# Pairing samples in the Z products of a DLRM interaction kernel

## The chip, the cores and the metric

The kernel runs on one NeuronCore of a Trainium2 chip. The metric is the device time of one execution in microseconds (us), as the median of several runs. A profile of one execution shows what each engine did: TensorE (PE for its matmuls, PEld for its weight loads), VectorE (DVE), ScalarE (ACT), GpSimd (POOL) and SyncE (SP), whose queue issues most DMAs.

## The reference

The batch has 2048 samples. Each sample has 26 embedding rows of 64 numbers, gathered from 26 tables, and a dense row of 256 numbers. With the sample index b:

```
x = layer_norm(dense_t @ Wd.T, gd, bd)                      # [b, 128]
y = layer_norm(einsum('bnd,ed->bne', sparse_t, Ws), gs, bs) # [b, 26, 128]
y = layer_norm(einsum('bne,pn->bep', y, Wsi), gsi, bsi)     # [b, 128, 32]
T = concatenate([x[:, None, :], swapaxes(y, 1, 2)], axis=1) # [b, 33, 128]
Z = einsum('bnd,bmd->bnm', T, T)                            # [b, 33, 33]
out = layer_norm(Z[:, TRIL_I, TRIL_J] @ Wl.T, gl, bl)       # 528 pairs, 512 out, 384 used
h = concatenate([out[:, :384], dense_t], axis=1)
h = relu(h @ W_top1 + b_top1); h = relu(h @ W_top2 + b_top2); y = h @ W_top3
```

The change is in Z, the products of all pairs of a sample's 33 feature vectors, and in how they are stored and read back.

## The kernel before, in words

**Tiling.** The 2048 samples are 16 batches (NB) of 128. A batch is four units (UB, index j from 0 to 3) of 32 samples (SU = 4 groups of 8: SQ, GU). All engines run the same body for batch i and unit j, written out by hand in order. The stages of a unit are staggered: in the slot of unit j, TensorE does the gather transposes (L516), the U matmuls of unit j-1 (L541), the variance products (L552), the Y matmuls of unit j-1 (L586 to L596) and the Z products of unit j-2 (L613). Between them lie pieces of the layers of earlier batches: the 640 by 512 layer in three fp32r passes (L480, L482, L485) and the first transposes of z (L576, L581) in slot 3, the first hidden layer (L463) in slots 0 and 1, the second (L650) in slot 2. The middle 12 or 13 batches are a hardware loop.

**Z.** `feat` holds per sample 128 rows (the feature dimension) of 34 columns (SLOTS): column 0 is x, column 1 is ones, and 2 to 33 are the 32 y vectors. For each of the 32 samples one fp32 matmul has the 32 y columns as weights and all 34 columns as moved data, and writes 32 PSUM partitions by 34 columns of `p_z`. The four groups s lie on four column tiles of the array (output partitions 32s to 32s+31), and the order goes round the four tiles. A fp32 matmul is two weight loads and two matmuls in the profile, so that a unit has 64 records of each at L613.

**From p_z to zc.** ScalarE copies `p_z` to `zs` (L800, two buffers), SyncE stores it to a DRAM scratch tensor (L390) and reads it back turned round (L373, `read_quarter`), so that a sample becomes one partition of `zb` with a row of 32 times 34 numbers. Four DMAs of 8 samples are one quarter of a batch. Quarter 3 of batch i-1 is read in slot 1 of batch i, quarters 0 and 1 in slot 3, quarter 2 in slot 0 of the next. In slot 3 ScalarE copies the diagonals of `zb` to `zc` (L745), then slots 0 and 1 (L747), and only then, in its own order, `et` (L752), for which TensorE waits ahead of L552. TensorE transposes `zc` (L576, L581).

**Queues.** SyncE takes its DMAs in the written order; in slot 2 the load of the next dense rows (L366) stands behind the reads of slot 1. GpSimd issues the 26 gathers of a batch (L452).

Of the kernel before, what the change touches and what calls it, by code (L numbers as in the profile page):

```python
# [7 lines left out]
F32 = mybir.dt.float32  # L8
F32R = mybir.dt.float32r
I32 = mybir.dt.int32  # L10
ALU = mybir.AluOpType
# [7 lines left out]
NF = len(VOCAB)  # L19
D = 64  # L20
E = 128
NP = 32
# [5 lines left out]
SQ = 4  # L28
GU = 8
SU = SQ * GU  # L30
UB = 4
SB = UB * SU
GB = UB * GU
NB = B // SB

NT = 13
# [6 lines left out]
UH = SU // 2  # L43
UNDER_WAY = 4
SLOTS = NP + 2
KC = 5
NK = 18
ZROW = NP * SLOTS
# [1 line left out]
ZPAD = 3 + NP * (SLOTS + 1)  # L50


COL_SUM, COL_ONE, COL_ONES = 31, 63, 96


def pair_at(p, k):
# [8 lines left out]
def interaction_rows():  # L65


    at = [pair_at(p, k + 1) for k in range(NK) for p in range(NP)]
    taken, rows = set(), []
    for pair in at:  # L70
        if pair is None or pair in taken:
            rows.append((-1, NP + 1, NP + 1))
            continue
        taken.add(pair)
        i, j = pair[0] + 1, pair[1] + 1
        rows.append((i * (i - 1) // 2 + j, pair[0], pair[1]))
    rows += [((p + 1) * p // 2, p, NP) for p in range(NP)]
    rows += [(-1, NP + 1, NP + 1)] * NP
    assert len(taken) == NP * (NP - 1) // 2 and len(rows) == KC * 128
    return rows  # L80

# [22 lines left out]

def dlrm_kernel(nc, a):

    scratch = nc.dram_tensor("products", (NB, 128, GB, SLOTS), F32, kind="Internal").ap()
    with ExitStack() as ctx:
        def sb(name, shape, dt=F32):
            return ctx.enter_context(nc.sbuf_tensor(name, shape, dt))  # L110
# [69 lines left out]
        y_sum = sb("y_sum", [E, SU])  # L180
        y_sd = sb("y_sd", [E, SU])
        y_rs = sb("y_rs", [E, SU])
        feat = sb("feat", [E, UB, SU, SLOTS])
        zs = sb("zs", [128, 2, GU, SLOTS])

        dense_x = sb("dense_x", [128, DD])
        dt = sb("dt", [128, 2, 128])
# [8 lines left out]
        zb = sb("zb", [128, ZPAD])  # L196
        zc = sb("zc", [128, KC * 128])
# [13 lines left out]
        p_t, p_q, p_u, p_z, p_a, p_b = (pb(n) for n in ("p_t", "p_q", "p_u", "p_z", "p_a", "p_b"))  # L211
        p_y = ctx.enter_context(nc.psum_tensor("p_y", [128, 1024], F32))
# [4 lines left out]
        slot_first = plain.rearrange("b p c -> b c p")  # L217


        ids_first_in = sem("ids_first_in")  # L220
# [19 lines left out]
        prepared = sem("prepared")  # L240
# [108 lines left out]
        def _(sp):  # L349
# [18 lines left out]
            def read_quarter(of, quarter):  # L368

                sp.sem_inc(read_begun, 1)  # L370
                for s in range(SQ):
                    at = 32 * s + GU * quarter
                    sp.dma_start(plain[at:at + GU],  # L373
                                 scratch[of, 32 * s:32 * s + 32, GU * quarter:GU * quarter + GU, :].rearrange("p g c -> g p c")
                                 ).then_inc(zb_in[quarter], 16)

            def body(i, n):
                units, layer, top = stages(n)
                for j in range(UB):
                    if n == 0 and j == 3:  # L380
                        load_top()
                    if j == 2 and n < NB - 1:

                        sp.wait_ge(dt_put, i + 1)
                        load_dense(i + 1)
                    if present(n, j)[2]:

                        of, quarter = (i - 1 if j < 2 else i), (j - 2) % UB
                        sp.wait_ge(zs_ready, UB * i + j - 1)
                        sp.dma_start(scratch[of, :, GU * quarter:GU * quarter + GU, :],  # L390
                                     zs[:, j % 2]).then_inc(z_stored[j % 2], 16)
                        if j < 2:

                            sp.wait_ge(z_stored[j % 2], 32 * i)
                            read_quarter(of, quarter)
                        if j == 3:

                            if layer:
                                sp.wait_ge(zc_ready, 2 * i)
# [58 lines left out]
        def _(pe):  # L458
# [46 lines left out]
            def body(i, n):  # L505
                units, layer, top = stages(n)
                for j in range(UB):
# [59 lines left out]
                    if j == 3 and layer:  # L567

                        if n == 1:

                            pe.wait_ge(wk_summed, 1)
                        pe.wait_ge(zc_ready, 2 * i)
                        if units:
                            pe.wait_ge(xt_ready, i + 1)
# [30 lines left out]
                    if lag2:  # L605

                        pe.wait_ge(y_ready, k - 1)
                        pe.wait_ge(xt_ready, i if j < 2 else i + 1)
                        after(pe, zs_ready, k - 2)
                        for g in range(GU):  # L610
                            for s in range(SQ):
                                f = feat[:, (j - 2) % UB, GU * s + g, :]
                                last = nc.tensor.matmul(p_z[32 * s:32 * s + 32, SLOTS * g:SLOTS * g + SLOTS],  # L613
                                                        f[:, 2:SLOTS], f, start=True, stop=True)
                        last.then_inc(z_done, 1)
                    if n == 0 and j == 1:

# [97 lines left out]
        def _(act):  # L715
# [14 lines left out]
            def body(i, n):  # L730
                units, layer, top = stages(n)
                for j in range(UB):
# [6 lines left out]
                        relu_2(1, p_b)  # L739
                    if j == 3 and layer:  # L740
                        for quarter in range(UB):
                            act.wait_ge(zb_in[quarter], 64 * i)
# [112 lines left out]
        def _(dve):  # L855
# [16 lines left out]
            nc.vector.memset(feat[:, :, :, 1], 1.0).then_inc(prepared, 1)  # L872
# [115 lines left out]
            def body(i, n):  # L988
                units, layer, top = stages(n)
                for j in range(UB):  # L990
# [49 lines left out]
                    if lag1:  # L1040
                        dve.wait_ge(y_sd_ready, k)
                        nc.vector.reciprocal(y_rs[:], y_sd[:]).then_inc(y_rs_ready, 1)  # L1042
                        dve.wait_ge(y_rs_ready, k)
                        after(dve, z_done, k - UB)
                        nc.vector.tensor_tensor(feat[:, (j - 1) % UB, :, 2:SLOTS], p_y[:].rearrange("e (b p) -> e b p", p=NP),  # L1045
                                                y_rs[:].unsqueeze(2).to_broadcast([E, SU, NP]), ALU.mult).then_inc(y_ready, 1)
                    if j == 0 and units:
                        dve.wait_ge(x_sd_ready, i + 1)
                        nc.vector.reciprocal(x_rs[:], x_sd[:]).then_inc(x_chain, 1)
# [6 lines left out]
                        nc.vector.tensor_tensor(x_full[:], x_g[:], bd_b[:], ALU.add).then_inc(x_ready, 1)  # L1056
                    if j == 3 and units:

                        after(dve, zc_ready, 2 * i)
# [85 lines left out]
```

## Time and profile before

| | |
|---|---|
| median of 3 runs | 603.61 us (602.34 to 604.22) |
| profiled execution | 602.95 us, of it 601.2 us span |
| PE busy | 546.3 us (91%), 7293 matmul records |
| DVE, POOL, ACT busy | 444.8, 400.6, 273.6 us |
| mean granted TensorE clock | 0.983 of full speed |

The span is from the first to the last instruction; 1.75 us lie around it. Busy is the time in which an engine has at least one instruction under way. A row of the timeline merges neighbouring instructions of one line: its start, its length, and how many (x). For matmuls, which overlap, the length of a row goes to the end of the last one.

### The profile page before, as it was taken

To read this page: it belongs to the slowest core of one execution; us is meant where nothing else is said; L and a number is where in the kernel's file an instruction comes from. 1 tells how busy PE (TensorE), PEld (TensorE's weight loads), DVE (VectorE), ACT (ScalarE), POOL (GpSimd) and SP (SyncE) were. 2 spreads that over 40 slices of the span, in tenths; PEclk is the share of its full clock that TensorE was granted. 3 is DMA by queue.
4 is the path that set the end of the run, shared out by engine and by line. 5 is a ranking of instruction groups with operands and counts; after the bars stand their busy time and mean duration, and the time that the engine had idled before them with its cause. 6 is when DMAs were issued, how large, how long until landed. Compare 5 with 4: busy or idle time off the path is not lost.

```text
span 601.2 us, 19038 instructions
## 1 busy us (share of the span) xinstructions
PE 546.3 (91%) x7293; PEld 441.9 (73%) x7293; DVE 444.8 (74%) x862; ACT 273.6 (46%) x647; POOL 400.6 (67%) x420
## 2 busy tenths in 40 slices
PE   2598789999999999999999999999999999999776
PEld 1475568788787878787787878787787878787565
DVE  5387888788787878787887888787877877787601
ACT  0125343645444464545445454635454454536321
POOL 6777776767777777777777777777777777771000
PEclk9979899999999999999999999999999999999889
DMA  3535435344443435344544344354544434352510
GB/s 89 161 105 125 63 64 61 65 62 72 54 67 59 59 65 61 62 66 69 54 69 58 62 66 55 63 71 64 63 72 54 65 60 62 61 64 39 53 15 2
DMA packets 97305, 39.04 MB, mean 65 GB/s; under 512 B 77313, under 2 KB 89217, under 8 KB 97281
## 3 DMA queue, kind: packets, MB, share of 16 engines
q1 hardware_dynamic: 83970, 25.07, 29.3%
q0 software_dynamic: 13312, 13.66, 12.2%
q8 instruction: 15, 0.25, 0.2%
q14 instruction: 8, 0.07, 0.1%
HBM read 29.76 MB, written 8.92 MB: 64 GB/s over the span
## 4 chain that ended last, share of the span: by engine, by line
PE 64%; DVE 13%; ACT 11%; issue 5%; DMA 3%; POOL 2%; SPq 0%; ACTq 0%; DVEq 0%
PE p_b L463 11%; PE p_u L541 9%; PE p_q L552 6%; PE p_z L613 6%; DVE y_sum L1032 4%; PE p_b L480 4%; PE p_y L592 3%; ACT y_sq L795 3%; PE p_b L482 3%; PE p_b L485 3%; PE p_y L586 3%; PE p_u L538 3%; PE p_t L516 3%; ACT zc L745 3%; POOL rows L452 2%
## 5 line engine op out<-in xcount | busy, mean ns | idle before, releaser
L452 POOL DMA_INDIRECT rows<-in_table,index x416 | 400.4, 963 | 143.8 <-issue 117.1
L541 PE MATMUL p_u<-wsi_c,rows_n 128*128 128x192 f32 (+4 forms) x512 | 90.8, 322 | 0.0
L541 PEld LDWEIGHTS p_u<-wsi_c,rows_n 128*128 128x128 f32 x512 | 78.9, 196 | 16.3 <-issue 16.3
L1045 DVE TENSOR_TENSOR feat<-p_y,y_rs 128x1024 f32<-128x1024 f32 x64 | 78.3, 1224 | 9.1 <-DVE y_rs L1042 3.7
L1032 DVE TENSOR_REDUCE y_sum<-y_sq 128x32 f32<-128x1024 f32 x64 | 77.9, 1217 | 6.1 <-ACT y_sq L795 2.0
L552 PE MATMUL p_q<-gram,et 128*128 128x128 f32 x416 | 62.9, 292 | 17.3 <-ACT et L752 17.3
L999 DVE TENSOR_TENSOR ut_low<-p_u,ut_high 128x512 fp32r<-128x512 f32 x64 | 44.2, 690 | 45.9 <-ACT ut_high L760 45.4
L552 PEld LDWEIGHTS p_q<-gram,et 128*128 128x128 f32 x416 | 54.6, 200 | 20.9 <-ACT et L752 20.9
L795 ACT ACTIVATE y_sq<-p_y 128x1024 f32<-128x1024 f32 x64 | 64.7, 1011 | 6.0 <-PE p_y L596 5.7
L760 ACT CAST ut_high<-p_u 128x512 fp32r<-128x512 f32 x64 | 37.7, 589 | 57.9 <-PE p_u L541 57.9
L613 PEld LDWEIGHTS p_z<-feat 128*32 128x32 f32 x4096 | 46.5, 111 | 18.9 <-issue 14.5
L613 PE MATMUL p_z<-feat 128*32 128x34 f32 x4096 | 56.2, 200 | 0.1
L752 ACT COPY et<-p_t 128x512 f32<-128x512 f32 (+1 forms) x64 | 32.4, 506 | 51.0 <-PE p_t L516 50.2
L787 ACT ACTIVATE sd_e<-var_g 128x8 f32<-128x8 f32 (+1 forms) x64 | 13.3, 208 | 85.4 <-DVE var_g L1009 74.9
L463 PE MATMUL p_b<-hz,w 128*128 128x128 f32 x336 | 49.5, 284 | 0.0
L803 ACT ACTIVATE y_sd<-y_sum,eps_col 128x32 f32<-128x32 f32 x64 | 20.6, 322 | 63.0 <-DVE y_sum L1032 63.0
L463 PEld LDWEIGHTS p_b<-hz,w 128*128 128x128 f32 x336 | 41.9, 191 | 1.2
L516 PE MATMUL p_t<-eye,rows 128*128 128x128 f32 x208 | 34.6, 281 | 7.8 <-DMA rows<-in_table,index 7.8
L1004 DVE TENSOR_TENSOR prod<-p_q,rows 128x512 f32<-128x512 f32 (+1 forms) x64 | 37.2, 581 | 4.2 <-PE p_q L552 4.1
L1014 DVE TENSOR_TENSOR rows_n<-rows,rs_e 128x512 f32<-128x512 f32 (+1 forms) x64 | 37.9, 591 | 2.2
L1007 DVE TENSOR_REDUCE var_e<-prod 128x8 f32<-128x512 f32 (+1 forms) x64 | 37.5, 586 | 2.2
L1042 DVE RECIPROCAL y_rs<-y_sd 128x32 f32<-128x32 f32 x64 | 22.3, 348 | 19.0 <-ACT y_sd L803 19.0
(140 smaller groups left out, 857.6 us busy)
## 6 DMA issues: line engine op xcount, KB each, us to landing
products<-zs SPq DMA_DIRECT2D x64, 136.0 KB
zb<-products SPq DMA_DIRECT2D x256, 34.0 KB
rows<-in_table,index POOLq DMA_INDIRECT x416, 3.4
dense_x<-in_dense SPq DMA_DIRECT2D x16, 128.0 KB
wl<-in_Wl_rows SPq DMA_DIRECT2D x1, 1280.0 KB
w<-in_W SPq DMA_DIRECT2D x2, 512.0 KB, 4.7
masks<-in_masks SPq DMA_DIRECT2D x1, 960.0 KB, 6.8
w1z<-in_W SPq DMA_DIRECT2D x1, 768.0 KB, 4.5
```

What stands on the lines that cost most here:

```text
L452: pool.indirect_dma_start(out=rows[:, j, g, :], out_offset=None, in_=a["table"], in_offset=bass.IndirectOffsetOnAxis(ap=index[:, n, t, g % ...
L463: last = nc.tensor.matmul(out, w1[:, c, 128 * m:128 * m + 128], hz[:, c, :] if c < 3 else dt_all[:, n - 2, c - 3, :], start=start and c == ...
L516: last = nc.tensor.transpose(p_t[:, 128 * m:128 * m + 128], rows[:, j, 2 * m:2 * m + 2, :].rearrange("r g d -> r (g d)"), eye[:])
L541: last = nc.tensor.matmul(p_u[:, NP * (lo - UH * of):NP * (hi + 1 - UH * of)], rows_n[:, t, :, :].rearrange("r h d -> r (h d)"), wsi_c[:, ...
L552: last = nc.tensor.matmul(p_q[:, 128 * m:128 * m + 128], et[:, m, :], gram[:], start=True, stop=True)
L613: last = nc.tensor.matmul(p_z[32 * s:32 * s + 32, SLOTS * g:SLOTS * g + SLOTS], f[:, 2:SLOTS], f, start=True, stop=True)
L760: nc.scalar.copy(ut_high[:], p_u[:]).then_inc(ut_high_ready, 1)
L795: nc.scalar.activation(y_sq[:].rearrange("e b p -> e (b p)"), p_y[:], ACT.Square).then_inc(sq_ready, 1)
L999: nc.vector.tensor_tensor(ut_low[:], p_u[:], ut_high[:].bitcast(F32), ALU.subtract).then_inc(ut_low_ready, 1)
L1014: nc.vector.tensor_tensor(rows_n[:, FIRST[j]:FIRST[j] + PAIRS[j]].rearrange("r t h d -> r (t h) d"), rows[:, j, 0:m, :], rs_e[:, 0:m].unsq ...
L1032: nc.vector.tensor_reduce(y_sum[:], y_sq[:], AX, ALU.add).then_inc(y_summed, 1)
L1045: nc.vector.tensor_tensor(feat[:, (j - 1) % UB, :, 2:SLOTS], p_y[:].rearrange("e (b p) -> e b p", p=NP), y_rs[:].unsqueeze(2).to_broadcast ...
```

## The change

A pair of samples shares 68 columns of `feat` (PW): ones and x of sample A, 32 y of A, 32 y of B, ones and x of B. For 28 of a unit's 32 samples one matmul has the 64 y columns of both as weights and all 68 columns as moved data, on one of two column tiles of 64. Of the 64 by 68 products the two diagonal blocks are used; the two cross blocks are computed and stored but not read. The last pair of each half stays as four matmuls of 32 by 34, since 8 times 68 columns would not fit the 512 of a PSUM bank; a unit then fills 510 columns (ZW) in place of 272.

`zs`, the scratch tensor and the store grow to 510 columns. Each group's read becomes two DMAs, one of 7 samples and one of 1. The order of a B sample's row in `zb` is shifted by two columns, and so the copy at L747 becomes four copies of 32 partitions each. The copy of x into `feat` (L774) becomes two, the one for A and the one for B. The writing of y into `feat` (L1045) has one more level in its pattern. The host's order of ids and two groups of rows of weights are changed to match.

```diff
-                    at = 32 * s + GU * quarter
-                    sp.dma_start(plain[at:at + GU],
-                                 scratch[of, 32 * s:32 * s + 32, GU * quarter:GU * quarter + GU, :].rearrange("p g c -> g p c")
+                    at, m = 32 * s + GU * quarter, s % 2
+                    of_s = scratch[of, 32 * s:32 * s + 32, quarter, :]
+                    sp.dma_start(by_parity[m][at:at + ZP],
+                                 of_s[:, 0:PW * ZP].rearrange("p (g c) -> g p c", c=PW)[:, :, SLOTS * m:SLOTS * m + SLOTS]
                                  ).then_inc(zb_in[quarter], 16)
+                    sp.dma_start(by_parity[m][at + ZP:at + GU],
+                                 of_s[:, PW * ZP:].rearrange("p (g c) -> g p c", g=1)).then_inc(zb_in[quarter], 16)
...
-                        for g in range(GU):
-                            for s in range(SQ):
-                                f = feat[:, (j - 2) % UB, GU * s + g, :]
-                                last = nc.tensor.matmul(p_z[32 * s:32 * s + 32, SLOTS * g:SLOTS * g + SLOTS],
-                                                        f[:, 2:SLOTS], f, start=True, stop=True)
+                        for g in range(ZP):
+                            for h in range(2):
+                                f = feat[:, (j - 2) % UB, GU * h + g, :]
+                                nc.tensor.matmul(p_z[64 * h:64 * h + 64, PW * g:PW * g + PW], f[:, 2:2 + 2 * NP], f,
+                                                 start=True, stop=True)
+                        for s in range(SQ):
+                            f = feat[:, (j - 2) % UB, GU * (s // 2) + ZP, :]
+                            m = s % 2
+                            last = nc.tensor.matmul(p_z[32 * s:32 * s + 32, PW * ZP:ZW], f[:, 2 + NP * m:2 + NP * m + NP],
+                                                    f[:, SLOTS * m:SLOTS * m + SLOTS], start=True, stop=True)
...
-                        nc.scalar.copy(zc[:, NK * NP:].rearrange("b (k p) -> b k p", p=NP), slot_first[:, 0:2, :]
-                                       ).then_inc(zc_ready, 1)
+                        for s in range(SQ):
+                            nc.scalar.copy(zc[32 * s:32 * s + 32, NK * NP:].rearrange("b (k p) -> b k p", p=NP),
+                                           one_and_x[s % 2][32 * s:32 * s + 32, 0:2, :]).then_inc(zc_ready, 1)
...
-                        nc.scalar.copy(feat[:].rearrange("e u (s g) c -> e c s u g", s=SQ)[:, 0],
-                                       p_a[:, 128:256].rearrange("e (s u g) -> e s u g", s=SQ, u=UB)).then_inc(xt_ready, 1)
+                        for m in range(2):
+                            nc.scalar.copy(feat[:].rearrange("e u (h g) c -> e c h u g", g=GU)[:, 1 + (PW - 2) * m],
+                                           p_a[:, 128:256].rearrange("e (h m u g) -> e m h u g", h=2, m=2, u=UB)[:, m]
+                                           ).then_inc(xt_ready, 1)
...
-                        nc.scalar.copy(zs[:, j % 2].rearrange("r g c -> r (g c)"), p_z[:, 0:GU * SLOTS]).then_inc(zs_ready, 1)
+                        nc.scalar.copy(zs[:, j % 2], p_z[:, 0:ZW]).then_inc(zs_ready, 1)
```

## Rows read from the trace of the kernel before

**Rows 1.** The page: busy time by engine, and the granted clock in 40 slices.

```profile
PE 546.3 (91%) x7293; PEld 441.9 (73%) x7293; DVE 444.8 (74%) x862; ACT 273.6 (46%) x647; POOL 400.6 (67%) x420
...
PEclk9979899999999999999999999999999999999889
```

**Rows 2.** Windows of one batch each, 13 from 97.25 to 532.94 us.

```profile
core 0: us, PE busy (x) PEld busy (x) DVE busy (x) ACT busy (x) POOL busy (x), PEclk, DMA share, GB/s
97.25:130.85 33.60, 32.58 (x454) 26.49 (x453) 26.27 (x51) 16.79 (x40) 24.36 (x26) 1.00 0.42 64
...
sum 435.69, PE 422.48 PEld 344.57 DVE 343.50 ACT 218.71 POOL 322.00; mean PE 32.50 PEld 26.51 DVE 26.42 ACT 16.82 POOL 24.77
```

**Rows 3.** Timeline of slot 3 of one batch: ScalarE's copies and the wait of TensorE.

```profile
282.60 1.36 PE L541 MATMUL p_u<-wsi_c,rows_n 128*128 128x96 f32 x8
...
283.07 1.25 ACT L745 COPY zc<-zb 128x576 f32<-128x576 f32 x1
...
284.22 0.31 ACT L747 COPY zc<-zb 128x64 f32<-128x64 f32 x1
284.43 0.48 ACT L752 COPY et<-p_t 128x384 f32<-128x384 f32 x1
...
284.96 0.94 PE L552 MATMUL p_q<-gram,et 128*128 128x128 f32 x6 [1.00 <-ACT et L752]
```

**Rows 4.** The page: the Z products, all 64 units.

```profile
L613 PE MATMUL p_z<-feat 128*32 128x34 f32 x4096 | 56.2, 200 | 0.1
```

**Rows 5.** Timeline: one unit's Z products and the next group.

```profile
305.55 0.77 PE L613 MATMUL p_z<-feat 128*32 128x34 f32 x64
...
306.24 0.94 PE L463 MATMUL p_b<-hz,w 128*128 128x128 f32 x6
```

**Rows 6.** Windows of the Z products alone in slot 2, 14 batches.

```profile
111.60:113.00 1.40, 0.77 (x64) 1.00 1.11 123
...
547.20:548.60 1.40, 0.77 (x64) 1.00 0.55 29
sum 19.90, PE 11.34; mean PE 0.81
```

**Rows 7.** Timeline: groups of full-array matmuls behind one another.

```profile
299.18 0.74 PEld L463 LDWEIGHTS p_b<-hz,w 128*128 128x128 f32 x6
...
299.84 0.53 PEld L463 LDWEIGHTS p_b<-dt_all,w 128*128 128x128 f32 x4
```

**Rows 8.** Groups of ScalarE by form: the copy of zs and one of 512 columns.

```profile
L800 ACT COPY zs<-p_z 128x272 f32<-128x272 f32 x64 | 24.4, 382 | 5.5 <-PE p_z L613 5.0
...
L752 ACT COPY et<-p_t 128x512 f32<-128x512 f32 x16 | 9.4, 585 | 39.8 <-PE p_t L516 39.8
```

**Rows 9.** The chain, 276 to 285 us: the store and the reads ahead of zc.

```profile
274.39 2.25 DMA products<-zs
...
276.79 0.28 SPq L373
...
277.26 0.28 SPq L373
...
278.18 4.32 DMA zb<-products
```

**Rows 10.** Timeline of the SP queue, 268 to 303 us.

```profile
290.88 3.76 SPq L373 DMA_DIRECT2D zb<-products  x8
300.27 0.37 SPq L390 DMA_DIRECT2D products<-zs  x1
```

**Rows 11.** The copies of y and x into feat, and ScalarE's wait for y_sum.

```profile
L1045 DVE TENSOR_TENSOR feat<-p_y,y_rs x64: 1223/1224/1227, 36.8 to 565.4; 128x1024 f32<-128x1024 f32 x64
...
L774 ACT COPY feat<-p_a x16: 407/414/419, 41.6 to 546.3; 128x128 f32<-128x128 f32 x16
...
282.34 0.32 ACT L803 ACTIVATE y_sd<-y_sum,eps_col 128x32 f32<-128x32 f32 x1 [1.01 <-DVE y_sum L1032]
```

**Rows 12.** The list of waits: TensorE idle with nothing to wait for.

```profile
PEld p_u L541 <- issue: 16.3, 64, 0.4
...
PEld p_z L613 <- issue: 14.5, 49, 0.4
...
PEld p_u L538 <- issue: 10.3, 60, 0.3
```

More of the change, by code:

```diff
@@ L45 @@
 SLOTS = NP + 2
+PW = 2 * SLOTS
+ZP = GU - 1
+ZW = PW * ZP + SLOTS
 KC = 5
@@ L50 @@
 ZPAD = 3 + NP * (SLOTS + 1)
-COL_SUM, COL_ONE, COL_ONES = 31, 63, 96
+COL_SUM, COL_ONE, COL_ONES = 31, 63, 64
 def pair_at(p, k):
@@ L76, in interaction_rows @@
         rows.append((i * (i - 1) // 2 + j, pair[0], pair[1]))
+    rows += [(-1, NP + 1, NP + 1)] * NP
     rows += [((p + 1) * p // 2, p, NP) for p in range(NP)]
-    rows += [(-1, NP + 1, NP + 1)] * NP
     assert len(taken) == NP * (NP - 1) // 2 and len(rows) == KC * 128
@@ L105, in dlrm_kernel @@
 def dlrm_kernel(nc, a):
-    scratch = nc.dram_tensor("products", (NB, 128, GB, SLOTS), F32, kind="Internal").ap()
+    scratch = nc.dram_tensor("products", (NB, 128, UB, ZW), F32, kind="Internal").ap()
     with ExitStack() as ctx:
@@ L182, in dlrm_kernel @@
         y_rs = sb("y_rs", [E, SU])
-        feat = sb("feat", [E, UB, SU, SLOTS])
-        zs = sb("zs", [128, 2, GU, SLOTS])
+        feat = sb("feat", [E, UB, SU // 2, PW])
+        zs = sb("zs", [128, 2, ZW])
         dense_x = sb("dense_x", [128, DD])
@@ L216, in dlrm_kernel @@
         diagonals = skew.rearrange("b p k -> b k p")
-        slot_first = plain.rearrange("b p c -> b c p")
+        shifted = zb[:, 2:2 + ZROW].rearrange("b (p c) -> b p c", c=SLOTS)
+        by_parity = (plain, shifted)
+        one_and_x = (plain.rearrange("b p c -> b c p"),
+                     zb[:, SLOTS:SLOTS + ZROW].rearrange("b (p c) -> b c p", c=SLOTS))
         ids_first_in = sem("ids_first_in")
@@ L389, in body @@
                         sp.wait_ge(zs_ready, UB * i + j - 1)
-                        sp.dma_start(scratch[of, :, GU * quarter:GU * quarter + GU, :],
-                                     zs[:, j % 2]).then_inc(z_stored[j % 2], 16)
+                        sp.dma_start(scratch[of, :, quarter, :], zs[:, j % 2]).then_inc(z_stored[j % 2], 16)
                         if j < 2:
@@ L398, in body @@
                             if layer:
-                                sp.wait_ge(zc_ready, 2 * i)
+                                sp.wait_ge(zc_ready, 5 * i)
                                 sp.sem_inc(read_begun, 1)
@@ L571, in body @@
                             pe.wait_ge(wk_summed, 1)
-                        pe.wait_ge(zc_ready, 2 * i)
+                        pe.wait_ge(zc_ready, 5 * i)
                         if units:
-                            pe.wait_ge(xt_ready, i + 1)
+                            pe.wait_ge(xt_ready, 2 * (i + 1))
                         for c in range(KC - 1):
@@ L607, in body @@
                         pe.wait_ge(y_ready, k - 1)
-                        pe.wait_ge(xt_ready, i if j < 2 else i + 1)
+                        pe.wait_ge(xt_ready, 2 * i if j < 2 else 2 * (i + 1))
                         after(pe, zs_ready, k - 2)
-                        for g in range(GU):
-                            for s in range(SQ):
-                                f = feat[:, (j - 2) % UB, GU * s + g, :]
-                                last = nc.tensor.matmul(p_z[32 * s:32 * s + 32, SLOTS * g:SLOTS * g + SLOTS],
-                                                        f[:, 2:SLOTS], f, start=True, stop=True)
+                        for g in range(ZP):
[8 more added lines that the diff above has]
+                                                    f[:, SLOTS * m:SLOTS * m + SLOTS], start=True, stop=True)
                         last.then_inc(z_done, 1)
@@ L741, in body @@
                         for quarter in range(UB):
-                            act.wait_ge(zb_in[quarter], 64 * i)
+                            act.wait_ge(zb_in[quarter], 128 * i)
                         act.wait_ge(sum_put, i)
@@ L870, in _ @@
             nc.vector.tensor_scalar(bs_pick[:], row_pick[:], gs_bs[:, 1:2], None, ALU.mult).then_inc(bs_picked, 1)
-            nc.vector.memset(feat[:, :, :, 1], 1.0).then_inc(prepared, 1)
+            nc.vector.memset(feat[:].rearrange("e u n c -> e (u n) c")[:, :, 0:PW - 1:PW - 2], 1.0).then_inc(prepared, 1)
             nc.vector.memset(zb[:], 0.0).then_inc(prepared, 1)
@@ L1044, in body @@
                         after(dve, z_done, k - UB)
-                        nc.vector.tensor_tensor(feat[:, (j - 1) % UB, :, 2:SLOTS], p_y[:].rearrange("e (b p) -> e b p", p=NP),
-                                                y_rs[:].unsqueeze(2).to_broadcast([E, SU, NP]), ALU.mult).then_inc(y_ready, 1)
+                        nc.vector.tensor_tensor(feat[:, (j - 1) % UB, :, 2:2 + 2 * NP].rearrange("e n (m p) -> e n m p", m=2),
+                                                p_y[:].rearrange("e (n m p) -> e n m p", m=2, p=NP),
+                                                y_rs[:].rearrange("e (n m) -> e n m", m=2).unsqueeze(3).to_broadcast([E, SU // 2, 2, NP]),
+                                                ALU.mult).then_inc(y_ready, 1)
                     if j == 0 and units:
@@ L1057, in body @@
                     if j == 3 and units:
-                        after(dve, zc_ready, 2 * i)
+                        after(dve, zc_ready, 5 * i)
                         nc.vector.tensor_reduce(skew[:, NP - 1:NP, 16], x_full[:], AX, ALU.add).then_inc(sum_put, 1)
@@ L1089 @@
     span_mask = (nth[:, None] == np.arange(SPAN)).astype(np.float32).reshape(NT, 128, SPAN).transpose(1, 0, 2)
-    ids = x["ids"].reshape(NB, 2, 2, UB, GU, NF).transpose(0, 1, 3, 2, 4, 5).reshape(NB, 2, NT, 128).transpose(3, 0, 2, 1)
+    ids = x["ids"].reshape(NB, 2, 2, UB, GU, NF).transpose(0, 1, 3, 4, 2, 5).reshape(NB, 2, NT, 128).transpose(3, 0, 2, 1)
     masks = np.zeros((3, KC * 128, 128), np.float32)
```

## The prediction

> **What bounds the kernel now.** I read the page first: TensorE is busy 91% of the span at almost full clock, the next engine 74% [rows 1]. A share of 91% is an average, so I read it batch by batch next: a steady batch takes 435.69 / 13 = 33.5 us, and TensorE is busy for 32.5 of them [rows 2]. The remaining 1.0 us is one gap in slot 3. There TensorE has finished the U matmuls of L541 and waits for `et`, which ScalarE copies only after `zc` [rows 3]. So TensorE's own queue sets the end nearly everywhere, and a change that lengthens it is paid in full; in slot 3 ScalarE's queue sets the end, and TensorE has 1.0 us of cover for work that it does between the Y matmuls of slot 2 and that wait. The Z products of slot 2 lie there.
>
> **Z before.** A unit's Z keeps TensorE busy 56.2 / 64 = 0.88 us [rows 4]; taking off the last matmul's own 0.20 us, first to last start is 0.68 us on average, and 0.77 - 0.20 = 0.57 in an undisturbed unit. From its last start to the next group's first it is another 0.12 us (0.69 from start to start, less 0.57) [rows 5]. In slot 2 the average busy time is 0.81, so 0.61 first to last [rows 6]; for the 50 other units it is then (64 x 0.68 - 14 x 0.61) / 50 = 0.70.
>
> What sets its pace? Six full-array records of 128 moved columns take 299.84 - 299.18 = 0.66 us, 0.110 each, that is 0.86 ns per moved column [rows 7]. At that price the 64 records of 34 columns would take 1.87 us one after another; they take 0.57, so the four column tiles run side by side. On one tile there are 16 records: 0.57 / 16 = 0.036 us each, where 34 columns at 0.86 ns give 0.029. The pace is thus that of the columns streamed through one tile, with some 0.005 us on top (the first step of a tile is longer, its weights aren't there yet).
>
> **Z after.** A tile now gets 14 records of 68 columns: 68 x 0.86 ns = 0.058, with the 0.005 on top 0.063. Thirteen steps and a first, longer one of about 0.05 more: 0.87 us. A weight load of 64 columns is half of one that fits in 0.110, so 0.055, and stays hidden under the stream. Streamed columns per tile rise from 16 x 34 = 544 to 14 x 68 + 2 x 34 = 1020, although there are fewer instructions: that is the heart of the matter, since the cross blocks are bought with stream time and half of the tiles are gone.
>
> Then come the four matmuls of 32 by 34 in the old tile size. Leaving Z for full-array matmuls takes 0.12 us where a step of 34 columns is 0.036, so a change of tile size costs about 0.09 us [rows 5]. I take it for this new change too: 0.06 + 0.09 to the first of them and 0.05 to the second record of each tile. In sum 0.87 + 0.15 + 0.05 = 1.07 us first to last. The undisturbed unit is 0.57 and the average 0.68; the excess falls late in a unit's 64 records, and I take it as gone with 36. Bounds: 0.92 if the change of size is free and the last four run on at once, 1.2 if half of the stalls stay and a switch is dearer. The Trainium skill ("TensorEngine Tiling (Array Packing)", Key Properties) says that changing the tiling mode, not just the tile, drains TensorE. The gap behind Z agrees. By that rule the new switch inside a unit costs its 0.09 us, 4.5 us over 50 units; without it the total would be that much lower.
>
> Exposed: 50 units x (1.07 - 0.70) = 18.5 us. The 14 units of slot 2 grow by 1.07 - 0.61 = 0.46 us and lie inside the 1.0 us of cover: nothing, as long as the wait for `et` stays longer than that. If that cover were gone they would cost 6.4 us more.
>
> **zc.** The copy of slots 0 and 1 holds ScalarE for 284.43 - 284.22 = 0.21 us until `et` starts [rows 3]. Four copies of 32 partitions have the same 64 elements per partition; the trace shows no copy of 32 partitions with 64 columns, and time goes by columns and a fixed part, so I take 0.21 each: 0.63 us more before `et`. Below, 0.1 each if fewer partitions were cheaper (0.2 in all), above 0.31, its whole duration, each (1.0 in all). In slot 3 this is on the path: the gap before L552 is 1.00 + 0.63 - 0.46, and per batch 0.63 is paid. 14 batches and the last one's zc, which waits alone: 15 x 0.63 = 9.5 us.
>
> **The store and the reads.** `zs` has 510 columns: between 382 ns for 272 and 585 ns for 512, so 0.58, 0.20 us more [rows 8]. It is hidden for its own engine by the 1.01 us idle before y_sd [rows 11]; what is later is the store. The store has 128 rows of 2040 bytes in place of 1088 and took 2.25 us [rows 9]; I add 0.15 to 0.35. The reads of quarter 3 are issued 0.47 us apart (276.79, 277.26) and the last, at 278.18, landed 4.32 us later, at 282.50; zc began at 283.07 [rows 3, 9]. Eight in place of four put the last issue 4 x 0.47 = 1.9 us later. But the 4.32 us are much longer than an issue, so the transfers wait behind one another, and the elements read are the same 1024 pieces of 136 bytes; the eight DMAs have little more to move. The dense load, now issued behind them all, also comes out of their way. I take a landing 0.8 us later in all, against 0.5 us of slack: 0.3 us per batch, 4 us. Bounds: 0, and 1.9 + 0.5 - 0.5 = 1.9 us per batch (27 us). SP's own queue: eight reads of slot 3 now take 3.76 us from 290.88; sixteen take 7.5 and end at 298.4, ahead of the next store at 300.27 [rows 10]. Nothing there is late.
>
> **Edits at nothing.** y into `feat` keeps 1024 elements per partition and its 1224 ns on VectorE, which is busy 26.4 of 33.5 us; twice 414 ns for x would at most delay slot 2's Z by 0.2 us, and the ReLUs behind it have the wait for `et` as cover [rows 2, 11]. If the y write were slower by a tenth, VectorE's slack still takes it. Order of ids and weight rows: no work.
>
> **Sum.** 18.5 + 9.5 + 4 = 32; I round down to 30 since part of the late landing runs beside the longer Z of slot 2. The profiled execution took 602.95 us (601.2 of span), 0.66 under the median of 603.61. 602.95 + 30 = 633.
>
> **Rivals.**
>
> A, the reads become the bound (chance 0.11): the landing moves by the full issue time and zc waits for it in each batch. For it: only 0.57 us lie between the last landing and zc [rows 3, 9]. Against it: the transfers queue behind one another already. 633 - 4 + 27 = 656 us.
>
> B, a record's price doesn't depend on its columns at these sizes (0.07). A page of the Trainium skill ("TensorEngine Tiling (Array Packing)", Instruction Overhead) says that each matmul has about 60 cycles of overhead and one of 1 column is as long as one of 60; that speaks for fewer and larger ones. As a mechanism here: 14 steps of 0.036 + 0.05 + 0.15 + 0.05 = 0.75 us, so 50 x 0.05 = 2.5 us for Z, and 602.95 + 2.5 + 9.5 + 2 = 617. Against it: 0.036 for 34 and 0.110 for 128 columns lie on a line of streamed columns, with almost nothing fixed [rows 5, 7].
>
> C, the faster side (0.06, with its part gains): TensorE's idle time with nothing to wait for, and the late excess in Z, come from instruction supply, and 28 fewer instructions per unit give it back. Those gaps before L541, L613 and L538 sum to 16.3 + 14.5 + 10.3 = 41 us [rows 12], the excess over 0.57 to (0.68 - 0.57) x 64 = 7. If all 41 went: 633 - 41 = 592. It decides from 30 of the 41 on. Against it: the gaps before L541 come in all 64 units, behind the transposes and L538 and not behind Z, and each place has a wait on a semaphore in the code.
>
> D, the two tiles don't hide their weight loads (0.06): 14 x (0.063 + 0.055) + 0.25 = 1.9 us per unit, 50 x 1.2 = 60 for Z, 602.95 + 60 + 14 = 677. Against it: loads are hidden with four tiles.
>
> **How the numbers follow.** My forecast has 0.70: 633 us, its own range 617 (Z at 0.92, narrow copies cheap, reads hidden: 11 + 3 + 0) to 647 (Z at 1.2, copies at 1.0: 25 + 15 + 4). The range for all reaches from B's 617 to A's 656; about 2 in 10 lies outside. Faster by over 0.3% (about what this measurement can tell from no change) is C: 0.04; within 0.3%, C with part of its gain, 0.02; slower 0.94.
>
> **What would show it.** Z at L613 with 36 records per unit, first to last start near 1.07 us and a gap of 0.15 us between the 28th and 29th record (B: 0.75 in all, D: 1.9); the wait of L552 for `et` near 1.2 to 1.5 us; four copies at L747's place 0.21 us apart; the last landing of quarter 3 within 0.5 us of zc's start; per-batch time near 35.2 us. The prediction is wrong if the Z of a unit is under 0.8 us, if the wait for `et` grows by over 1.5 us (A), or if TensorE's gaps without a cause shrink by more than 20 us in all (C).

## The result, and the profile after

The changed kernel takes 680.1 us (678.5 to 682.6, 8 runs) against 604.1 us for the kernel before (8 runs): ratio 1.126, 95% interval 1.124 to 1.128. It is 76 us slower. I had forecast 633 and a range up to 656, so slower was right, and the time is 47 us above the forecast and 24 above the range.

The profiled execution has a span of 680.6 us. The page, busy time and granted clock, then the head of the chain:

```profile
PE 598.7 (88%) x5501; PEld 482.7 (71%) x5501; DVE 447.7 (66%) x862; ACT 307.6 (45%) x711; POOL 399.5 (59%) x420
...
PEclk9659789897998989799998979899997989899979
...
SPq 30%; PE 24%; DMA 17%; issue 13%; ACT 8%; DVE 6%; POOL 2%; ACTq 0%; DVEq 0%
```

TensorE has 1792 records fewer and is busy 52 us longer. The clock, which stood at 9 nearly throughout [rows 1], now drops every few slices. And the chain is no longer mainly TensorE's: SP's queue has 30% of it and DMAs 17%, TensorE 24%.

The windows of twelve batches (columns as in [rows 2]):

```profile
125.20:164.30 39.10, 35.41 (x342) 28.72 (x342) 26.62 (x50) 18.99 (x45) 26.46 (x28) 0.94 0.32 68
...
sum 464.80, PE 429.52 PEld 348.65 DVE 319.14 ACT 227.55 POOL 299.03; mean PE 35.79 PEld 29.05 DVE 26.60 ACT 18.96 POOL 24.92
```

A batch takes 464.80 / 12 = 38.7 us, 5.2 more than before: TensorE is busy for 3.3 of them and idle for 1.9 more.

One unit's Z on the timeline, to be held against [rows 5]:

```profile
303.74 1.05 PE L621 MATMUL p_z<-feat 128*64 128x68 f32 x28
304.72 0.27 PE L626 MATMUL p_z<-feat 128*32 128x34 f32 x8
304.92 0.94 PE L471 MATMUL p_b<-hz,w 128*128 128x128 f32 x6
```

From start to the next group's start it is 1.18 us, and first to last start about 1.05: I had predicted 1.07. Between the 28th record's start (303.74 + 1.05 - 0.22 = 304.57) and the 29th lie 0.15 us, as predicted.

Slot 3 of one batch, ScalarE and TensorE (compare [rows 3]):

```profile
315.21 1.36 PE L549 MATMUL p_u<-wsi_c,rows_n 128*128 128x96 f32 x8
316.80 1.24 ACT L758 COPY zc<-zb 128x576 f32<-128x576 f32 x1 [1.49 <-DMA zb<-products]
317.94 1.29 ACT L761 COPY zc<-zb 32x64 f32<-32x64 f32 x4
319.26 0.48 ACT L766 COPY et<-p_t 128x384 f32<-128x384 f32 x1
...
319.79 1.17 PE L560 MATMUL p_q<-gram,et 128*128 128x128 f32 x6 [3.21 <-ACT et L766]
```

Two things are late. zc waits 1.49 us for the reads, and the four narrow copies take 319.26 - 317.94 = 1.32 us until `et`, where one took 0.21. TensorE's wait is 3.21 us, against 1.00. What comes behind it stands in three windows of TensorE (busy, instructions, granted clock, DMA share, GB/s):

```profile
316.60:319.80 3.20, 0.01 (x1) 1.00 0.44 134
320.00:323.40 3.40, 3.40 (x17) 0.55 0.11 22
324.00:330.00 6.00, 6.00 (x63) 1.00 0.33 74
```

After the idle stretch the clock is 0.55 of full speed, that is mostly at its lower level of 1.2 GHz, for 3.4 us, and then full again. This is in no step of my prediction.

The pieces of the chain from the zc of the batch before to this one, to be held against [rows 9]:

```profile
276.89 0.14 ACT zc L758
...
285.73 1.22 PE p_z L621 x28
...
287.22 0.59 ACT zs L816
287.97 0.35 SPq L399
...
288.71 0.32 SPq L380
...
297.89 0.51 SPq L383
...
299.07 2.87 DMA products<-zs
...
306.97 3.24 DMA products<-zs
...
310.36 0.28 SPq L380
...
310.83 0.54 SPq L383
...
314.49 2.08 DMA zb<-products
```

The stores land after 2.87 and 3.24 us in place of 2.25. The DMA of one sample (L383) is issued in 0.51 to 0.54 us, nearly twice the 0.28 of a read before, and the eight issues reach from 310.36 to 315.00, 4.64 us, against 1.67. The waits close into a ring that a batch goes round once. From the start of zc the chain runs through `et` and TensorE to slot 3's Z, `zs` and store (276.89 to 287.97, 11.1 us; 9.7 to 9.8 in most other batches). From there it doesn't leave SP's queue and its DMAs until the next zc at 316.80: sixteen reads, store, landing, eight reads, store, landing, eight reads, landing. The list of SP's waits says it more briefly (waited for, us in total, times, longest). Before, SP waited for `zs` ahead of every one of the 64 stores:

```profile
SPq L390 <- ACT zs L800: 314.4, 64, 18.9
```

Now it does so ahead of 23. It finds the others ready and comes late itself:

```profile
SPq L399 <- ACT zs L816: 189.2, 23, 19.7
```

### The profile page after: what moved, and what is told of

It reads as the page before. It is cut to its first block, busy times and chain, and to the rows that moved or that the text cites. A ratio compares the mean times of both kernels' runs of the same rounds, so it can differ in the third digit from the quotient of the medians.

```text
span 680.6 us, 16190 instructions
## 1 busy us (share of the span) xinstructions
PE 598.7 (88%) x5501; PEld 482.7 (71%) x5501; DVE 447.7 (66%) x862; ACT 307.6 (45%) x711; POOL 399.5 (59%) x420
## 4 chain that ended last, share of the span: by engine, by line
SPq 30%; PE 24%; DMA 17%; issue 13%; ACT 8%; DVE 6%; POOL 2%; ACTq 0%; DVEq 0%
SPq L383 16%; SPq L380 12%; DMA products<-zs 11%; DMA zb<-products 5%; PE p_q L560 3%; PE p_z L621 3%; ACT zc L761 3%; PE p_a L584 2%; POOL rows L460 2%; PE p_b L572 2%; PE p_y L600 2%; PE p_y L594 2%; PE p_u L549 2%; DVE y_sum L1048 1%; ACT zs L816 1%
## 5 line engine op out<-in xcount | busy, mean ns | idle before, releaser
L560 PE MATMUL p_q<-gram,et 128*128 128x128 f32 x416 | 69.2, 312 | 43.1 <-ACT et L766 43.1
L560 PEld LDWEIGHTS p_q<-gram,et 128*128 128x128 f32 x416 | 59.8, 217 | 46.8 <-ACT et L766 46.8
L549 PE MATMUL p_u<-wsi_c,rows_n 128*128 128x192 f32 (+4 forms) x512 | 90.8, 322 | 0.0
L549 PEld LDWEIGHTS p_u<-wsi_c,rows_n 128*128 128x128 f32 x512 | 78.9, 196 | 16.1 <-issue 16.1
L621 PEld LDWEIGHTS p_z<-feat 128*64 128x64 f32 x1792 | 59.5, 139 | 17.7 <-issue 15.9
L621 PE MATMUL p_z<-feat 128*64 128x68 f32 x1792 | 68.6, 229 | 0.0
L774 ACT CAST ut_high<-p_u 128x512 fp32r<-128x512 f32 x64 | 37.5, 587 | 58.2 <-PE p_u L549 54.5
L524 PE MATMUL p_t<-eye,rows 128*128 128x128 f32 x208 | 34.5, 280 | 8.8 <-DMA rows<-in_table,index 8.8
L816 ACT COPY zs<-p_z 128x510 f32<-128x510 f32 x64 | 37.1, 580 | 10.9 <-PE p_z L626 10.7
L819 ACT ACTIVATE y_sd<-y_sum,eps_col 128x32 f32<-128x32 f32 x64 | 20.6, 321 | 41.4 <-DVE y_sum L1048 40.6
```

What stands on the lines that cost most here:

```text
L549: last = nc.tensor.matmul(p_u[:, NP * (lo - UH * of):NP * (hi + 1 - UH * of)], rows_n[:, t, :, :].rearrange("r h d -> r (h d)"), wsi_c[:, ...
L560: last = nc.tensor.matmul(p_q[:, 128 * m:128 * m + 128], et[:, m, :], gram[:], start=True, stop=True)
L621: nc.tensor.matmul(p_z[64 * h:64 * h + 64, PW * g:PW * g + PW], f[:, 2:2 + 2 * NP], f, start=True, stop=True)
L816: nc.scalar.copy(zs[:, j % 2], p_z[:, 0:ZW]).then_inc(zs_ready, 1)
```

## The experiments

Four parts make the change: paired Z, larger store (with the wider `zs` copy), split reads, narrow copies. The first six runs take parts out of the changed kernel. The code cuts are shortened where they have `...`.

**1. Reads and copies undone.** The wide `zs` gets 34 more columns, a second copy of the last 34 of `p_z`, so that eight samples are one uniform read.

```diff
-                    sp.dma_start(by_parity[m][at:at + ZP],
-                                 of_s[:, 0:PW * ZP].rearrange("p (g c) -> g p c", c=PW)[:, :, SLOTS * m:SLOTS * m + SLOTS]
+                    sp.dma_start(by_parity[m][at:at + GU],
+                                 of_s.rearrange("p (g c) -> g p c", c=PW)[:, :, SLOTS * m:SLOTS * m + SLOTS]
                                  ).then_inc(zb_in[quarter], 16)
-                    sp.dma_start(by_parity[m][at + ZP:at + GU],
-                                 of_s[:, PW * ZP:].rearrange("p (g c) -> g p c", g=1)).then_inc(zb_in[quarter], 16)
...
-                        for s in range(SQ):
-                            nc.scalar.copy(zc[32 * s:32 * s + 32, NK * NP:].rearrange("b (k p) -> b k p", p=NP),
-                                           one_and_x[s % 2][32 * s:32 * s + 32, 0:2, :]).then_inc(zc_ready, 1)
+                        nc.scalar.copy(zc[:, NK * NP:].rearrange("b (k p) -> b k p", p=NP), one_and_x[0][:, 0:2, :]
+                                       ).then_inc(zc_ready, 1)
```

> The changed kernel with two parts taken out: each group of 8 samples is again read by one DMA (zs has 544 columns, the last 34 filled by a second copy), and slots 0 and 1 of zb are copied by one instruction over 128 partitions. That copy takes x and ones for half of the samples from the wrong place. What is left is the paired Z and the larger store. Theory 1 (the Z products cost TensorE 0.36 us per exposed unit, the rest of the loss comes from split reads and narrow copies that lengthen the wait for et until the granted clock falls): 620 to 632 us, wait for et back under 1.5 us, mean clock 0.97 or more. Theory 2 (the paired Z by itself drags the clock and the time): still above 655 us, clock near 0.93.

Measured: 619.0 us, ratio 1.027 (1.022 to 1.031), clock 0.98, 1 us under theory 1's interval. TensorE's wait for `et` in the list of waits (us in total, times, longest):

```profile
PE p_q L559 <- ACT et L764: 10.6, 18, 1.6
```

In the changed kernel:

```profile
PE p_q L560 <- ACT et L766: 43.1, 18, 3.7
```

And in the kernel before:

```profile
PE p_q L552 <- ACT et L752: 17.3, 18, 1.6
```

The paired Z neither drags the clock nor costs more than foreseen; theory 2 falls.

**2. Only the reads whole** (first part of the diff above).

> The changed kernel with whole reads of 8 samples (four DMAs per quarter), the four narrow copies stay. Theory 1: the narrow copies still hold et by 1.1 us more than before, so the wait is about 1.0 + 1.1 - 0.4 = 1.7 us and the clock stays up: 634 to 645 us. Theory 2: above 655. Theory 3 (the reads are all of the loss beyond Z): as e5_reads_and_copies_undone, within 3 us.

Measured: 640.9 us, ratio 1.061 (1.056 to 1.065), clock 0.968, waits 26.6 us in total. Inside theory 1's interval, 22 us above run 1: the narrow copies. The waits of a steady batch are 1.62 to 1.75 us.

**3. Only the copies undone** (second part of the diff).

> The changed kernel with one copy of slots 0 and 1 over 128 partitions (half of the samples get x and ones from the wrong place), the split reads stay. Theory 1: the wait for et is 1.1 us shorter than in the changed kernel, 1.8 us, and with it most of the half-clock stretches go: 640 to 655 us. Theory 3: within 18 us of the changed kernel at the same clock, 662 to 680.

Measured: 654.1 us, ratio 1.083 (1.077 to 1.088), clock 0.953, waits 30.5 us. Inside theory 1's interval. Split reads cost 35 us over run 1.

**4. Only Z undone.**

```diff
-                            for h in range(2):
-                                f = feat[:, (j - 2) % UB, GU * h + g, :]
-                                nc.tensor.matmul(p_z[64 * h:64 * h + 64, PW * g:PW * g + PW], f[:, 2:2 + 2 * NP], f,
+                            for s in range(SQ):
+                                f = feat[:, (j - 2) % UB, GU * (s // 2) + g, :]
+                                m = s % 2
+                                nc.tensor.matmul(p_z[32 * s:32 * s + 32, PW * g + SLOTS * m:PW * g + SLOTS * m + SLOTS],
+                                                 f[:, 2 + NP * m:2 + NP * m + NP], f[:, SLOTS * m:SLOTS * m + SLOTS],
                                                  start=True, stop=True)
```

Runs 4, 5 and 6 also have one matmul of zeros into `p_z` ahead of the first batch.

> The changed kernel with its layout, store, reads and copies, but the 28 paired samples are multiplied one by one again (32 matmuls of 32 by 34 on four column tiles; the cross blocks aren't computed). Theory 1: Z gives back 50 x 0.36 = 18 us, but the slot 2 units give back nothing, and the long wait and the half clock stay: 658 to 667 us, clock 0.92 to 0.94. Theory 2: below 640, clock back to 0.98.

Measured: 687.7 us, ratio 1.138 (1.133 to 1.144), clock 0.903. Both theories missed. With less work on TensorE the kernel is 8 us slower:

```profile
PE p_q L561 <- ACT et L769: 71.3, 18, 5.6
```

The wait grew by 28 us in total, more than Z's 64 x 0.36 = 23. In three of the four units SP's queue sets the pace, and TensorE only arrives earlier and idles longer. One Z of a batch does lie in the ring, between zc and slot 3's store; but there the clock is lower after the longer wait. Over this stretch it is 0.66 to 0.68 in nine batches, where in nine of the changed kernel it is 0.82 to 0.83 six times and 0.69 three times, and the nine stretches take 93.68 us, against 91.75. What Z gave back the clock took. The rest of the 8 us lies in SP's part, and no run here says why.

**5. Only the store left** (the diffs of runs 1 and 4 together).

> As e5_reads_and_copies_undone (whole reads, one copy of slots 0 and 1, with x and ones wrong for half of the samples), and Z undone too: 32 matmuls of 32 by 34. Left of the change are the wider zs copy, the store of twice the size and a second small copy into zs. If the paired Z is what e5_reads_and_copies_undone still paid: 603 to 607 us. Rival (the wide store and copies pay part of it): 609 to 619.

Measured: 606.6 us, ratio 1.006 (1.003 to 1.009). The wide store and copies cost 3 us, and the paired Z the 12 us between this and run 1. The difference can be followed: TensorE is busy for 571.4 us in run 1 and 550.8 here, 20.6 more, and the wait for `et` falls from 19.0 here to 10.6 there, 8.4 less, which leaves 12.2. I had 64 units at some 25 us, less 6.4 for the cover in slot 2, so both terms were a little off.

**6. Z and copies undone: split reads behind the wide store.**

> The changed kernel with Z and the narrow copies undone (one copy, x and ones wrong for half of the samples): split reads and wide store are left. If the split reads cost much only behind the later and larger store: 640 to 668 us with a wait of 2 to 4 us. Rival (they cost as little as in e2_split_reads, and it was the paired Z that made them dear): under 622.

Measured: 657.7 us, ratio 1.090 (1.084 to 1.096), clock 0.929. It is as slow as run 3, so the split reads don't need the paired Z to be dear. The condition for which I had named 640 to 668 us holds: over run 5 they cost 51 us.

The next runs add parts to the kernel before.

**7. Narrow copies alone**

```diff
-                        nc.scalar.copy(zc[:, NK * NP:].rearrange("b (k p) -> b k p", p=NP), slot_first[:, 0:2, :]
-                                       ).then_inc(zc_ready, 1)
+                        for s in range(SQ):
+                            nc.scalar.copy(zc[32 * s:32 * s + 32, NK * NP:].rearrange("b (k p) -> b k p", p=NP),
+                                           slot_first[32 * s:32 * s + 32, 0:2, :]).then_inc(zc_ready, 1)
```

> The kernel before with one part of the change: the copy of slots 0 and 1 of zb in four copies of 32 partitions. At 0.33 us each, as they stand in the changed kernel, 1.1 us per batch ahead of et: 618 to 624 us, wait for et 2.1 us, clock as before. At the 0.21 us each that I had predicted: 613.

Measured: 640.3 us, ratio 1.056 (1.049 to 1.063), clock 0.930. The wait is the 2.1 us that I expected, but the clock isn't as before, and the time is 16 us over the upper end. The timeline of one slot 3, and the windows behind it:

```profile
371.09 1.29 ACT L748 COPY zc<-zb 32x64 f32<-32x64 f32 x4
372.40 0.48 ACT L753 COPY et<-p_t 128x384 f32<-128x384 f32 x1
...
372.94 1.65 PE L552 MATMUL p_q<-gram,et 128*128 128x128 f32 x6 [2.08 <-ACT et L753]
```

```profile
372.94:375.70 2.76, 2.76 (x11) 0.50 0.14 25
375.80:379.20 3.40, 3.40 (x49) 0.50 0.15 27
380.00:383.00 3.00, 3.00 (x15) 1.00 0.42 95
```

Behind a wait of 2.08 us the clock is at 1.2 GHz for over 6 us, and the six records of L552 take 1.65 us in place of 0.94. It doesn't fall behind each such wait. Two whole batches, with waits of 2.11 and 2.07 us:

```profile
192.29:229.19 36.90, 34.79 (x454) 0.91 0.39 57
...
264.79:299.33 34.54, 32.47 (x455) 1.00 0.44 61
```

Of twelve steady batches five are at 0.91 (36.9 to 37.4 us), four at 0.95 (35.6 to 35.8) and three at 1.00 (34.5 to 34.9), with waits of 2.05 to 2.26 us in all of them: the same kernel in the same run shows what the half clock costs. The four copies are 371.09 to 372.40, 0.33 us apart, with a length of 0.305 each; one of 128 partitions is 0.317.

**8. The same, with the wait filled.**

```diff
+                        if j == 3 and n == 2:
+                            pe.wait_ge(q_used, k)
+                            for _ in range(8):
+                                nc.tensor.matmul(p_q[:], wk_high[:, 0, 0:128], wk_high[:, 1, :], start=True, stop=True)
                         pe.wait_ge(et_ready, k + 1)
```

> As e1_narrow_copies, with eight fp32r matmuls of 512 columns (1.9 us, written to p_q and overwritten) in slot 3 ahead of the wait for et. If 20 of the 36 us of e1_narrow_copies are the half clock: 618 to 624 us at a clock of 0.97 or more. If the copies cost more than their time ahead of et in another way: 632 or more.

Measured: 622.6 us, ratio 1.030 (1.027 to 1.034), clock 0.97. This is inside the first interval. The copies are as late as before; only idle was replaced by work that nothing reads. So 18 of the 36 us of run 7 are the clock, the other 18 the copies' own time (15 x 1.1 = 16.5).

**9. The changed kernel, wait filled** (twelve such matmuls).

> The changed kernel with twelve added fp32r matmuls of 512 columns (zero use: they write p_q, which the next group overwrites) in slot 3 ahead of the wait for et, in the batches of the loop: 12 x 0.235 = 2.8 us, the length of the wait. Nothing else is changed, the reads and copies are as late as before. Theory 1 (idle of some 3 us lowers the granted clock, and the half clock costs about 2 us per batch on the path): 640 to 660 us, clock 0.97 or more. Rival (the half clock costs nothing, since the reads set the end): 676 to 685 us with a higher clock.

Measured: 661.3 us, ratio 1.095 (1.092 to 1.099), clock 0.974. The clock's share in the changed kernel is 19 of 76 us, about 1.3 per batch and not 2. My upper limit was missed by 1 us; the rival (the clock is free) by 15.

**10. Split reads alone**

```diff
-                    sp.dma_start(plain[at:at + GU],
-                                 scratch[of, 32 * s:32 * s + 32, GU * quarter:GU * quarter + GU, :].rearrange("p g c -> g p c")
-                                 ).then_inc(zb_in[quarter], 16)
+                    for lo, hi in ((0, GU - 1), (GU - 1, GU)):
+                        sp.dma_start(plain[at + lo:at + hi],
+                                     scratch[of, 32 * s:32 * s + 32, GU * quarter + lo:GU * quarter + hi, :].rearrange("p g c -> g p c")
+                                     ).then_inc(zb_in[quarter], 16)
```

> The kernel before with one part of the change: every read of 8 samples in two DMAs of 7 and 1; Z, store and copies as before. Theory 1 (eight issues of a quarter take 4.7 us in place of 1.7, and zc waits for the last): 640 to 660 us, wait for et 3 to 4 us, clock 0.93 to 0.96. Rival (the store of 2040 byte rows is what makes the landing late): under 620 us.

Measured: 611.6 us, ratio 1.011 (1.006 to 1.017), clock 0.975. A miss for theory 1, in favour of the rival.

**11. Split 4 and 4**

> As e2_split_reads, but in two DMAs of 4 and 4 samples. If only the number of DMAs counts, the same as e2_split_reads within 5 us. If the DMA of one sample is dear by itself (0.51 us to issue against 0.28 to 0.34 for the others), the quarter is issued in 3.8 us in place of 4.7 and the time is 10 to 20 us shorter than that of e2_split_reads.

Measured: 606.2 us, ratio 1.004 (1.002 to 1.007). The reads of four samples are issued in 0.255 us each (median), those of run 10 in 0.508 for the dearer half. The DMA of one sample is thus dearer to issue by itself. What this is worth in time is less clear: the two runs differ by 5 us, at the edge of what I had named for no difference and below the 10 of the other case, and their intervals touch.

**12. Split reads and wide store, nothing else.** The store's rows get 238 columns of zeros.

> As e2_split_reads, and each row of the store is 2040 bytes in place of 1088 (238 columns of zeros that nothing reads); the copy into zs keeps its 272 columns. If the larger store's landing in SP's ring is what turns 7.5 us into 51: 635 to 655 us, wait for et 2.3 us or more. If the wider copy and the layout are needed for it: under 625.

Measured: 662.8 us, ratio 1.095 (1.092 to 1.098), clock 0.917, waits 52.5 us. It is 8 us over the interval that I had named for the store as the cause, and far from the under 625 of the other case. So 7 us for the split reads (run 10), 3 for the wide store with its wider copies (run 5), and 58 for both. The chain shows why. With split reads alone, the landings of two stores and of the last read:

```profile
305.82 1.78 DMA products<-zs
...
312.58 2.36 DMA products<-zs
...
319.24 2.35 DMA zb<-products
```

With the wide store too:

```profile
365.98 3.06 DMA products<-zs
...
374.05 2.89 DMA products<-zs
...
381.22 2.31 DMA zb<-products
```

The two stores land 1.28 and 0.53 us later, and when SP is never ahead, every landing stands in series in its queue. With whole reads SP waits for `zs` ahead of each store, and the later landing is hidden. Split reads use that slack up and the wide store goes beyond it.

**13. Reads moved under a store's landing.** In the changed kernel, quarter 1 is read in slot 0 between the issue of the store and the wait for it.

```diff
+                            if j == 0:
+                                sp.wait_ge(z_stored[1], 32 * (i - 1) + 16)
+                                read_quarter(of, 1)
                             sp.wait_ge(z_stored[j % 2], 32 * i)
                             read_quarter(of, quarter)
...
-                            for m in range(2):
-                                sp.wait_ge(z_stored[m], 32 * i + 16)
-                                read_quarter(of, m)
+                            sp.wait_ge(z_stored[0], 32 * i + 16)
+                            read_quarter(of, 0)
```

> The changed kernel with the reads of quarter 1 moved from slot 3 to slot 0 of the next batch on SP's queue, behind the issue of slot 0's store and ahead of the wait for its landing; the same DMAs, one landing of 2.9 us a batch less in series. If SP's ring is the bound of the changed kernel, some 2 us per batch and the half clock go: 630 to 655 us. If the reads' landing alone, and not the ring, sets zc: 675 to 683.

Measured: 714.6 us, ratio 1.182 (1.177 to 1.186), clock 0.911. Both expectations missed, and on the bad side. From slot 0's store to slot 1's it is now 350.09 to 360.57, 10.5 us, where it was 7.8 (337.69 to 345.49 in the changed kernel): 4.9 us of issue came in for 2.9 us of landing. 14 x 2.7 = 38 us, near the 34 us lost.

```profile
350.09 0.39 SPq L399 DMA_DIRECT2D products<-zs  x1
...
360.57 0.45 SPq L399 DMA_DIRECT2D products<-zs  x1
```

The other side of the move shows where SP's queue isn't alone. From slot 3's store to slot 0's it is 10.4 us (380.58 to 391.00), where it was 11.1 (287.97 to 299.07): eight reads less, 4.9 us of issue, gave back only 0.7, because there the store now waits for `zs`:

```profile
349.30 0.59 ACT zs L818
```

So from slot 0's store to zc SP's queue is the bound, and between the stores of slots 3 and 0 TensorE's own path is only about 1 us shorter.

**14. The changed kernel, et ahead of zc** on ScalarE (five lines moved).

> The changed kernel with the copy of et moved ahead of those of zc in slot 3 on ScalarE. TensorE does L560 and L572 at once, and waits at L584 for zc instead, some 1.4 us less; if the wait falls to about 1.5 us, the clock stays up: 635 to 655 us. If the reads' issue is the bound of the whole ring, no more than 10 us are gained: 668 to 678.

Measured: 643.9 us, ratio 1.066 (1.061 to 1.071), clock 0.968. The 36 us gained are a shorter ring. From zc's start to slot 3's store it is now 7.3 us, where it was 9.7 to 11.1:

```profile
301.74 0.13 ACT zc L763
...
309.05 0.35 SPq L399
```

TensorE does L560 and L572 beside zc and no longer behind it, and waits 0.65 to 1.8 us at L584 in place of about 3 in one piece at L560, so that the clock stays up too. A batch takes 35.8 us in place of 38.7. How much of this is order and how much is clock, these runs don't part; the 19 us of run 9 lie inside the same 36 us and are not to be added to them.

**15. The kernel before, et ahead of zc.**

> The kernel before with the copy of et moved ahead of those of zc in slot 3. The wait of 1.0 us before L552 goes, and zc is ready about when TensorE comes to L576: 14 x 1.0 us less, 588 to 592 us. If TensorE then waits at L576 as long: 602 to 605.

Measured: 601.6 us, ratio 0.997 (0.994 to 0.999; of 12 runs one of 1669 us is left out). It is ahead of the kernel before by 2 us, 0.3%, and not by the 14 us of my first case; it is just under the 602 to 605 us of the second. The wait before L552 is gone, and another stands a little later in the same slot:

```profile
287.58 1.44 PE L480 MATMUL p_b<-wk_low,zt_high 128*128 128x512 f32 x5 [1.23 <-DVE zt_low L1023]
```

## Why the prediction was wrong

**Z: right.** 1.05 us against 1.07, the change of tile size 0.15 us as foreseen, and no late stall in a unit's 36 records: first start to last end is 1.25 us in nearly all of them. The rule of streamed columns per tile held, and rivals B and D fell. So did C: TensorE's gaps without a cause stay as they were, 16.1 us ahead of L549 and 15.9 ahead of L621. Of the 18.5 us, 12 were paid (run 5 to run 1).

**Narrow copies: mis-sized.** I took 0.21 us each, with 0.31 as the upper end; they stand 0.33 apart, so 1.1 us per batch and not 0.63, 18 us and not 9.5 (run 8).

**"Nothing there is late" is the step that failed.** It is the prediction's reading of SP's queue, with 4 us for the split reads in the sum. I took 0.47 us per issue for all reads; the DMA of one sample takes 0.51 to issue alone and a pair stands 1.21 from the next, 0.61 per issue. Sixteen reads of slot 3 fill SP's queue for 9.7 us, and slot 0's store, whose `zs` was ready at 297.60 + 0.58 = 298.18, goes out at 299.07. I had counted the later landing once, ahead of zc, and hidden most of it. In a queue that is never ahead each landing counts, three of them in a batch, and the ring then sets a batch at 38.7 us. The prediction's own sign for rival A came true: TensorE's wait for `et` grew by 2.2 us, over the 1.5 it names. But A had this place and not the ring, and its 656 us was too low. Going from whole to split reads in the changed kernel costs 39 us (run 2 to the result), not 4. A slip beside it: the terms of the sum make 33.5 + 3 x 0.37 + 0.63 + 0.3 = 35.5 us per batch, and not the 35.2 that it names as a sign.

**The clock: not in the prediction at all.** All my terms were durations at full clock. Behind the longer waits TensorE's work runs at half speed: 19 us here (run 9), 18 in run 7. A wait of 2.1 us is followed by it in nine of twelve batches of run 7 (clock 0.930), one of about 1.65 us in run 2 seldom (0.968); single batches have it even behind 1.29 us (run 5). The Trainium skill ("TensorE: Matmul & The Clock Gate", "Why this matters for your kernels") warns of idle gaps between bursts of matmuls for this reason; the windows of run 7 agree, already behind a wait of 2.08 us.

In sum: 3 for the store, 12 for Z, 22 for the copies (run 1 to run 2) and 39 for the split reads make 76 us. Each difference holds its share of the clock. The order in which they are added matters, since split reads cost 7 us by themselves and 51 to 55 behind the wide store (runs 6 and 12).

What stays open: why four copies of 32 partitions stand 0.33 us apart where the next instruction after one of 128 comes in 0.21, why the DMA of one sample is dearer to issue than one of eight, and why the clock falls behind some waits of about 2 us and not behind others of the same length.

## What to carry to other kernels

Count what a tile streams, not instructions: two small products in one matmul double the columns and halve the tiles. A wait on the critical path costs its length and, behind many waits of 2.1 us and more here, the half clock too. Filling it gave back 18 of 36 us in run 7's kernel and 19 of 76 in the changed one, with the wait's own length still paid. A queue with slack hides a longer issue or a longer landing but not both, so add the two over one turn of the ring before calling either free. And where queues and engines wait for each other in a ring, changing the order inside it can shorten the whole turn (run 14).

## What had not been expected of the hardware

A DMA that reads 32 pieces of 136 bytes for one sample takes 0.51 us to issue, one of 128 pieces for four samples 0.255, one of 224 for seven 0.335 and one of 256 for eight 0.278: the issue doesn't follow the number of pieces. The clock fell behind idle of 2.1 us, and the work of the next 6 us ran at 1.2 GHz (run 7), though not in each batch. And taking work off TensorE made a kernel slower (run 4), since the idle grew and with it the half clock.
